# A DLRM tower on one core: ScalarE's list in the one-hot stage, the order of the tiles behind it, and quadrant moves on two queues

### What does this kernel compute?

```python
# ids (512, 26); 26 tables of 1,000 to 125,000 rows x 128, float32
e = jnp.stack([tbl_0[ids[:, 0]], ..., tbl_25[ids[:, 25]]], axis=1)   # (512, 26, 128)
T = jnp.concatenate([r_dense[:, None, :], e], axis=1)                # (512, 27, 128)
Z = jnp.einsum('bnd,bmd->bnm', T, T)
z = Z[:, iu0, iu1]                                                   # upper triangle, 351 pairs
h = jnp.concatenate([z, r_dense], axis=1)                            # (512, 479)
h = jnp.maximum(h @ W_top1 + b_top1, 0.0)                            # (512, 512)
h = jnp.maximum(h @ W_top2 + b_top2, 0.0)                            # (512, 256)
y = h @ W_top3                                                       # (512, 1)
```

### What was edited?

In the steps of the one-hot stage ScalarE now casts `t_hi` of the next field but one before its own one-hot chunks (in the first two fields behind the first of them). The row groups of tiles 0 and 1, which stood two at a time behind fields 3 and 5 and singly behind 7, 8, 10 and 11, stand singly behind fields 4 to 11. Behind the stage rows (2, 0) comes ahead of the first Gram matmuls, `dense` of tile 0 and rows (2, 1) and (2, 2) ahead of, or between, the Gram halves of tile 1; rows (3, 2) and (3, 3) and layer 2 of tile 1 stand between layer 1 of tile 2 and the Gram of tile 3. Of the four quadrant moves of tiles 0 to 2, SyncE issues two and ScalarE two, the latter between its two high copies of the second Gram half. The wait for all lookups goes from the Gram of tile 1 to `dense` of tile 0.

```diff
-ROWS_AFTER = {3: [(0, 0), (0, 1)], 5: [(0, 2), (0, 3)], 7: [(1, 0)], 8: [(1, 1)], 10: [(1, 2)], 11: [(1, 3)]}
+ROWS_AFTER = {4: [(0, 0)], 5: [(0, 1)], 6: [(0, 2)], 7: [(0, 3)], 8: [(1, 0)], 9: [(1, 1)], 10: [(1, 2)], 11: [(1, 3)]}
...
+SCALAR_MOVES = 2
...
-    steps += [("gram", 0, 0), ("gram", 0, 1), ("rows", 2, 0), ("gram", 1, 0), ("gram", 1, 1), ("rows", 2, 1),
-              ("dense", 0, 0), ("layer1", 0, 0), ("layer1", 0, 1), ("rows", 2, 2), ("layer2", 0, 0), ("rows", 2, 3),
+    steps += [("rows", 2, 0), ("gram", 0, 0), ("gram", 0, 1), ("dense", 0, 0), ("rows", 2, 1), ("gram", 1, 0),
+              ("rows", 2, 2), ("gram", 1, 1), ("layer1", 0, 0), ("layer1", 0, 1), ("rows", 2, 3), ("layer2", 0, 0),
               ("gram", 2, 0), ("gram", 2, 1), ("dense", 1, 0), ("layer1", 1, 0), ("layer1", 1, 1),
-              ("rows", 3, 0), ("rows", 3, 1), ("rows", 3, 2), ("dense", 2, 0), ("layer1", 2, 0), ("layer1", 2, 1),
-              ("rows", 3, 3), ("gram", 3, 0), ("gram", 3, 1), ("layer2", 1, 0), ("layer2", 2, 0), ("dense", 3, 0),
-              ("layer1", 3, 0), ("layer2", 3, 0), ("turn", 0, 0), ("layer3", 3, 0)]
+              ("rows", 3, 0), ("rows", 3, 1), ("dense", 2, 0), ("layer1", 2, 0), ("layer1", 2, 1),
+              ("rows", 3, 2), ("rows", 3, 3), ("layer2", 1, 0), ("gram", 3, 0), ("gram", 3, 1), ("layer2", 2, 0),
+              ("dense", 3, 0), ("layer1", 3, 0), ("layer2", 3, 0), ("turn", 0, 0), ("layer3", 3, 0)]
...
-                low_stars(sp, t, range(QUADS - (SHARED_MOVES if t == TILES - 1 else 0)), low_in[t])
+                low_stars(sp, t, range(QUADS - (SHARED_MOVES if t == TILES - 1 else SCALAR_MOVES)), low_in[t])
...
-                    if t == 1 and i == 0:
-                        pe.wait_ge(lookup_copied, K_OH)
...
                     if t == 0:
+                        pe.wait_ge(lookup_copied, K_OH)
...
-                    for n, k in enumerate(mine_in(i)[1:]):
+                    rest = mine_in(i)[1:]
+                    if rest and i < HEADED:
+                        one_hot(rest[0])
+                    if i + 2 < K_OH:
+                        high_part(i + 2, 0, OH_CHUNKS[i + 2])
+                    if rest and i >= HEADED:
+                        one_hot(rest[0])
+                    if i:
+                        copy_lookups(i - 1)
+                    for k in rest[1:]:
                         one_hot(k)
-                        if n == 0 and i:
-                            copy_lookups(i - 1)
-                    if i and len(mine_in(i)) < 2:
-                        copy_lookups(i - 1)
                     if i + 1 < K_OH:
                         one_hot(mine_in(i + 1)[0])
-                    if i + 2 < K_OH:
-                        high_part(i + 2, 0, OH_CHUNKS[i + 2])
...
                     copy_high(nc.scalar.copy, t, i, halves % HALVES, first)
+                    if t < TILES - 1 and i == 1:
+                        low_stars(nc.scalar, t, range(QUADS - SCALAR_MOVES, QUADS), low_in[t])
```

### What did one profiled run look like?

One profiled execution on the slowest core, in us unless ns is written; L12 is line 12 of the kernel. 1 busy time (PEld: TensorE's weight loads), 2 busy tenths in 40 slices (PEclk: granted clock), 3 DMA queues, 4 the chain that ended last, 5 costly groups with the idle time before them and its releaser, 6 DMA issues.

```text
span 111.6 us, 2626 instructions
## 1 busy us (share of the span) xinstructions
PE 100.6 (90%) x981; PEld 86.2 (77%) x981; DVE 78.7 (71%) x202; ACT 78.5 (70%) x169; POOL 71.0 (64%) x68
## 2 busy tenths in 40 slices
PE   4999899999749999999999897889889978899993
PEld 4977577888538888888888696779689958798990
DVE  5589999989199899999997039992239810289532
ACT  4188998998996999999968359995229670187011
POOL 7577878877778887788787777776777300005000
PEclk9999999999999999999999999999999999999999
DMA  2599999999685879951011112312122200001000
GB/s 85 192 374 397 384 380 396 391 340 294 195 290 118 283 130 275 371 183 46 26 47 47 47 51 57 84 55 65 50 75 59 61 9 0 0 6 20 7 0 1
DMA packets 7413, 16.44 MB, mean 147 GB/s; under 512 B 2124, under 2 KB 3048, under 8 KB 7272
## 3 DMA queue, kind: packets, MB, share of 16 engines
q1 hardware_dynamic: 5368, 12.36, 32.7%
q0 software_dynamic: 1888, 3.71, 11.3%
q10 hardware_dynamic: 144, 0.20, 0.5%
HBM read 16.02 MB, written 0.00 MB: 144 GB/s over the span
## 4 chain that ended last, share of the span: by engine, by line
PE 63%; DVE 11%; DMA 8%; SPq 7%; issue 5%; ACT 4%; ACTq 0%; DVEq 0%
PE work L397 19%; PE work L399 18%; PE work L418 7%; PE work L364 6%; SPq L274 5%; PE work L457 5%; DMA table<-small 5%; DVE hot L651 3%; PE tp L383 3%; DMA Zt<-table 3%; DVE Zt L499 3%; DVE table L491 3%; ACT t_hi L512 2%; DVE t_lo L622 2%; PE work L467 2%
## 5 line engine op out<-in xcount | busy, mean ns | idle before, releaser
L347 POOL DMA_INDIRECT rows<-tbl,idx x56 | 67.2, 1200 | 17.8 <-issue 14.6
L397 PE MATMUL work<-hot,t_hi 128*128 128x512 f32 x108 | 43.3, 401 | 3.0 <-DVE hot L651 2.9
L399 PE MATMUL work<-hot,t_lo 128*128 128x512 f32 x108 | 42.2, 391 | 0.0
L651 DVE TENSOR_SCALAR hot<-ids_bc,rownum 128x512 fp32r<-128x512 int32 x87 | 36.3, 479 | 2.3 <-DMA ids_bc<-ids_oh 1.4
L397 PEld LDWEIGHTS work<-hot,t_hi 128*128 128x128 f32 x108 | 20.4, 189 | 9.4 <-DVE hot L651 4.5
L399 PEld LDWEIGHTS work<-hot,t_lo 128*128 128x128 f32 x108 | 20.4, 188 | 3.7
L622 DVE TENSOR_TENSOR t_lo<-table,t_hi 128x1280 fp32r<-128x1280 f32 (+3 forms) x14 | 16.5, 1181 | 3.3 <-ACT t_hi L512 3.2
L593 ACT COPY XT<-tp 128x512 f32<-128x512 f32 (+1 forms) x16 | 9.9, 642 | 10.8 <-PE tp L383 9.3
L418 PE MATMUL work<-XT 128*58 128x52 f32 x512 | 14.7, 217 | 2.4 <-DVE Zt L499 1.0
L418 PEld LDWEIGHTS work<-XT 128*58 128x58 f32 x512 | 14.1, 133 | 3.4 <-issue 2.0
L529 ACT ACTIVATE apart<-ids_bc,minus_row 128x512 f32<-128x512 int32 x21 | 15.0, 716 | 2.4 <-DMA ids_bc<-ids_oh 2.4
(11 more groups left out here) (44 smaller groups left out, 59.1 us busy)
## 6 DMA issues: line engine op xcount, KB each, us to landing
table<-small SPq DMA_DIRECT2D x6, 640.0 KB, 6.6
ids_bc<-ids_oh SPq DMA_DIRECT2D x12, 256.0 KB, 5.7
table<-small SPq DMA_DIRECT2D x4, 512.0 KB, 8.4
w_sb<-w SPq DMA_DIRECT2D x1, 1024.0 KB, 8.4
rows<-tbl,idx POOLq DMA_INDIRECT x56, 4.7
table<-small SPq DMA_DIRECT2D x2, 320.0 KB, 5.3
w_sb<-w SPq DMA_DIRECT2D x1, 512.0 KB, 9.7
dense_t<-dense SPq DMA_DIRECT2D x1, 256.0 KB, 7.0
```

Of the source, the lines that this page charges most:

```text
L347: nc.gpsimd.indirect_dma_start(rows[:, t, place - FIRST, :], None, tbls[f], bass.IndirectOffsetOnAxis(ap=idx[:, t, place - FIRST:place - F ...
L397: nc.tensor.matmul(bank, t_hi[:, i % PARTS, c * D:(c + 1) * D], hot[:, k % HOTS, :], start=c == 0, stop=False)
L399: last = nc.tensor.matmul(bank, t_lo[:, i % PARTS, c * D:(c + 1) * D], hot[:, k % HOTS, :], start=False, stop=c == n - 1)
L651: nc.vector.tensor_scalar(hot[:, k % HOTS, :], ids_bc[:, i % IDS, :], rownum[:, v, c:c + 1], None, ALU.is_equal).then_inc(hot_dve, 1)
```

### What were the times without the change?

| | before |
|---|---|
| median of 3 runs | 114.61 us |
| profiled execution, its own time | 113.39 us |
| its span in the profile | 111.6 us |
| TensorE (PE) busy | 100.6 us, 90% |
| VectorE (DVE) busy | 78.7 us, 71% |
| ScalarE (ACT) busy | 78.5 us, 70% |
| GpSimd (POOL) busy | 71.0 us, 64% |
| granted TensorE clock | 1.0 of full speed in all slices |

### Did it help?

Faster: a run takes 1.8% less time than it did.

The kernel with the change takes 112.21 us, the kernel before 115.0 us (medians of ten each); the ratio is 0.9819, with a 95% interval from 0.9766 to 0.9872. In a second comparison it was 111.74 against 114.64 us, ratio 0.9789 (0.9717 to 0.9861). So the change makes the kernel about 2% faster, by the ratios 2.1 to 2.4 us; both intervals include 2%, so whether it is more or less than that is open. The medians are 2.8 and 2.9 us apart, because the ratios leave out most executions in which TensorE's clock fell and the medians count them.

A forecast was written before the change was run, and what follows sets the result against it. TensorE was taken as the bound, busy for 100.6 of 111.6 us, so only its waits could be won back. The terms summed as 114.6 - 1.8 - 1.2 = 111.6 us, range 109.8 to 113.6.

The forecast's parts named there:

- The one-hot term: One-hot stage: casting t_hi some 5 us sooner and moving one early row copy wins back about 1.8 of 2.2 us.
- ScalarE is nearly full and gives some back: One-hot stage: a field with its row copy costs ScalarE about TensorE's 5.0 us, so part of the 2.2 us is lost.
- The term of the tiles: Behind the one-hot stage: the new order and two quadrant moves issued on ScalarE together bring 1.2 us.
- ScalarE pays for its moves: Tiles: issues between ScalarE's copies release the Gram bank about 1.5 us later, delaying tile 1's second Gram half and rows (2, 3).
- Tile 0 was to win 0.8 us at layer 1: Layer 1 of tile 0: estimated to win 0.8 us, with about 1.6 us of issues taken out of SyncE's row.
- The forecast gain at tile 2: Tile 2: estimated to win more than tile 0's 0.8 us, most taken back by work before the last Gram matmuls.
- The step that was wrong: Tail: layer 2 of tile 1 no longer stands behind the last Gram matmuls, counted within the 1.2 us; no separate size.
- The rival of the prediction: Tiles: Gram halves wait for ScalarE in three tiles, 3 x 1.5 us against 1.8 won, about 117 us; slower by over 2%: 0.07.

### Why was the prediction right, and where its terms were off?

**Main cause.** The kernel got faster because TensorE no longer stands still for 2.21 us in the middle of the one-hot stage. ScalarE used to cast `t_hi` last in its list of a field, behind a one-hot chunk that had to wait for TensorE to free a slot, so the cast came at 29.08 us and VectorE's `t_lo` and the next chunks behind it. Moved to the head of the list it starts at 24.39 us. From the 32nd one-hot chunk, the last ahead of the first row transposes, to the last one-hot matmul the old kernel needs 40.00 us and the kernel with the change 38.28 us. With the order of that list alone put into the old kernel it is 38.32 us; with the other edit of the stage alone, the spread row copies, it is 40.00 us, and a wait of 1.74 us is left. In measured times the list alone gave 113.12 against 115.72 us (ratio 0.9719, 0.9583 to 0.9855), and against the executions of the old kernel that kept a granted clock of 1.0 (median 114.2 us) 1.1 us; the rows alone gave 114.14 us (ratio 1.0002, 0.996 to 1.0045).

**The forecast.** It said 111.6 us, 2.6% faster, in two terms: 1.8 us from that wait and 1.2 us from the order and the moves behind the stage. The direction and the cause are right. The first term is right in size too, the second is too large, and one cost of the old wait was missing. That the time came so near (112.21 us, and 111.74 in a second comparison) is in part luck: the two terms measured 1.7 and 0.4 to 0.8 us, not 3.0 us together. The sum started from 114.6 us, a median that includes executions in which the clock fell, a cost that the prediction does not name and that the change mostly takes away. The 15 further executions of the old kernel with a clock of 1.0 have a mean of 114.2 us, the four of the kernel with the change in the second comparison 111.8 us.

**The one-hot term: 1.8 us forecast, 1.7 us from the 32nd chunk on, 1.22 us against the first trace.** The last one-hot matmul starts at 61.44 instead of 62.66 us. The 0.50 us between the two readings lie ahead of the 32nd chunk, which starts at 23.16 instead of 22.66 us. They are not shown to be a price of the change. The old order of the list started that chunk at 22.66, 22.89 and 23.63 us in three profiled executions with the same instructions up to there, the new order at 22.74 to 23.69 us in seven; the first profile of the old kernel had the earliest start of all. The reasoning was right that ScalarE is nearly full and gives some back: TensorE waits for one-hot chunks that ScalarE now makes behind the cast, once near the start and again at 35.02 us, where the kernel with the change loses about 0.5 us of its lead. The two places in its timeline, ScalarE and then TensorE:

```profile
10.88 1.05 ACT L512 CAST t_hi<-table 128x1024 fp32r<-128x1024 f32 x1 [0.44 <-DMA table<-small]
11.84 0.62 ACT L539 ACTIVATE hot<-apart 128x512 fp32r<-128x512 f32 x1
...
12.52 0.50 PE L398 MATMUL work<-hot,t_hi 128*128 128x512 f32 x1 [0.86 <-ACT hot L539]
...
35.02 0.50 PE L398 MATMUL work<-hot,t_hi 128*128 128x512 f32 x1 [0.21 <-ACT hot L539]
```

The cast at the head of the list waits 0.44 us for its table to land, with a chunk behind it that TensorE wants at once. Most of the 0.86 us is absorbed, since TensorE waited for VectorE a little later anyway (0.64 us in the old kernel), and 0.17 us stay (the 17th chunk starts at 15.82 against 15.65 us).

**What the term left out: the clock.** A second profile of the old kernel, of an execution of 115.55 us, has the same wait of 2.21 us, and right behind it the matmuls start 0.43 us apart instead of 0.23, with a granted clock of 0.83 in the stretch from 30 to 40 us, that is a part at 1.2 and the rest at 2.4 GHz. This costs another 1.47 us there; from the 32nd chunk to the last it takes 41.53 instead of 40.00 us. The first profile had the wait and kept 2.4 GHz. Idle time just ahead of the fall is also what the Trainium skill names, in "TensorE: Matmul & The Clock Gate", section "The HAM clock gate": the engine's clock is gated down to half when it has been idle. The traces agree as to the place (2.21 us of idleness, then the slow matmuls), but also show the same idleness without a fall. The prediction has no term for the clock; the first profile shows 1.0 in all slices.

**The term of the tiles: 1.2 us forecast, 0.4 to 0.8 us measured.** With the one-hot part alone the kernel takes 112.36 us, with all of the change 111.74 us. In the traces it is 48.56 us from the last one-hot matmul to the end with the change, and 48.94 to 49.37 us in four traces of the old order of the tiles that have no wait for gathered rows. The forecast that ScalarE pays for its moves was right: 1.4 us between its copies, of which the second Gram half of tile 1 sees 0.80 us of waiting. Tile 0 was to win 0.8 us at layer 1; it starts 1.59 us sooner (73.42 against 75.01), 0.37 us more than the one-hot stage hands over, with four more row transposes ahead of it. The forecast gain at tile 2 was right too and larger: its layer 1 starts 3.21 us sooner (89.19 against 92.40), 1.99 us more than the stage hands over, with four fewer transposes ahead of it, and with all moves back on SyncE the way from the first move to layer 1 is 0.86 us longer.

The step that was wrong comes behind it. The prediction counted as a gain that layer 2 of tile 1 no longer stands behind the Gram matmuls of the last tile. But those eight matmuls had filled a hole. From the end of that Gram to the last layer 1 the copies and the moves need 4.54 us with either kernel; in the old one TensorE had 3.72 us of layer 2 to do in them, in the new one half of it, and it waits 1.72 us for the moves. Put ahead of the Gram, the 1.8 us lie on the path, and the lead falls from 3.21 to 1.58 us. With layer 2 of tile 1 put back, the stretch from layer 1 of tile 2 to the end took 19.96 instead of 20.81 us: 0.85 us that the change gives away. This rests on one trace of each kernel and on one execution of 110.81 us with a clock of 1.0, on another chip.

**The rival of the prediction**, that ScalarE has no room for 1.5 us of issues per tile, did not come about: it loses about that time at tile 0 (1.4 us) and less at the next two (0.7 and 0.9 us), and TensorE feels 0.80 us of it, once.

**A risk that no one had on the list.** The change asks for rows (2, 2) ahead of the second Gram half of tile 1, when GpSimd may not have gathered them yet. In the execution of 115.11 us two gathers of the one-hot stage took 3.47 and 3.48 us, and the 32nd gather started at 59.52 us, against 55.59 us in the execution of 111.82 us; TensorE then waited 3.32 us, and the clock fell behind it, as it did behind the old wait. It is not rare: two variants that keep these rows early, one with all moves on SyncE and one with layer 2 of tile 1 put back, waited 2.59 and 2.68 us for them in their profiled executions, and five of their eight executions had a lower clock. With rows (2, 2) put back behind layer 1 of tile 0 the kernel took 111.55 us (ratio 0.9763, 0.9693 to 0.9834) and four executions lay within 0.33 us. Whether they would have held with a late gather was not seen.

### What carries over to other kernels?

In an engine's list, put first what others build on and last what must wait for a consumer's release; but look at what the promoted item itself waits for, since all behind it waits along. Before moving matmuls out of the tail, look for the hole that they fill: work in a stretch that copies and transfers bound is free, and the same work ahead of it is not. Compare two traces also from a point behind the start: here the start alone differed by 0.97 us with the same instructions. Take a second profile of a kernel whose times spread by more than the effect that you want to see: here it showed a cost of the old wait that the first had not.

### What was not expected of the hardware?

The same idle time of 2.21 us of TensorE was followed by the lower clock in one profiled execution of the old kernel and not in the other; where it fell, it cost 1.47 us. Waits of 2.59, 2.68 and 3.32 us were followed by it in the three profiled executions that have them, and with the spread row copies alone, where 1.74 us of wait are left, none of ten executions had it.

In the execution of 115.11 us of the kernel with the change GpSimd's indirect gathers take 0.94 to 0.95 us behind the one-hot stage and 0.94 to 3.48 us in it (3.97 us is the longest in any trace). The longest here ended within 0.2 us of the end of a row of VectorE's work. VectorE and GpSimd:

```profile
54.49 1.66 DVE L656 TENSOR_SCALAR hot<-ids_bc,rownum 128x512 fp32r<-128x512 int32 x4
56.33 2.07 DVE L656 TENSOR_SCALAR hot<-ids_bc,rownum 128x512 fp32r<-128x512 int32 x5 [0.18 <-PE work L400]
...
52.80 3.48 POOL L348 DMA_INDIRECT rows<-tbl,idx  x1 [0.30 <-issue]
```

The Trainium skill, "SBUF — State Buffer", section "SBUF: two separate sides", says that VectorE (in some of its modes) and GpSimd use a shared pair of ports under an exclusive lock, and that GpSimd can't write the descriptors of its DMAs while VectorE holds it. These rows fit this (a gather from 52.80 to 56.28 us, VectorE without a gap until 56.15). The other long gather of the same execution, from 28.39 to 31.86 us, ended in the middle of a row of VectorE's work (29.29 to 32.73 us), so the end of that work is not what ends every long gather. No run here took VectorE's work away to show the cause.
